# Passing 32 by 32 blocks through DRAM, and reordering VectorE and ScalarE, in a two-layer graph kernel

**Profiler page.** The page is one execution under the profiler, slowest core; times in us unless marked ns, Lnnn a source line. Parts: engine busy times, 40 slices in busy tenths (PEclk is TensorE's granted clock), DMA queues, the critical chain, the costliest instruction groups (busy, mean ns, idle before and its releaser), DMA issues.

```text
span 445.6 us, 7813 instructions
## 1 busy us (share of the span) xinstructions
PE 422.4 (95%) x2576; PEld 373.1 (84%) x2576; DVE 355.5 (80%) x918; ACT 288.2 (65%) x597; POOL 213.1 (48%) x306
## 2 busy tenths in 40 slices
PE   8999999899899998999999999999999999899994
PEld 6897978789788797987879788797988889789894
DVE  4978877788778878787888778878877878778886
ACT  4776567575665847667675765866667676664673
POOL 3283472725627265392634728265392635722211
PEclk9999999999999999999999999999999999999998
DMA  8801312514225151331424225152341425020102
GB/s 269 286 11 54 121 55 61 145 57 124 93 59 176 31 159 60 107 119 41 151 68 126 92 55 182 31 159 60 84 141 43 152 68 158 13 63 31 49 0 96
DMA packets 33656, 42.86 MB, mean 96 GB/s; under 512 B 5328, under 2 KB 20944, under 8 KB 33616
## 3 DMA queue, kind: packets, MB, share of 16 engines
q1 hardware_dynamic: 33040, 41.84, 30.5%
q10 hardware_dynamic: 576, 0.52, 0.4%
HBM read 26.61 MB, written 8.39 MB: 79 GB/s over the span
## 4 chain that ended last, share of the span: by engine, by line
DVE 25%; SPq 20%; ACT 17%; POOL 13%; DMA 11%; issue 8%; PE 3%; DVEq 1%; ACTq 0%; POOLq 0%
SPq L268 18%; DMA adj<-in_adj_t 9%; POOL adj_l L988 7%; ACT x L613 6%; POOL x_l L981 4%; DVE x1s L821 4%; DVE wgt L911 3%; DVE y_l L816 3%; ACT x_abs L588 3%; DVE u L737 2%; DVE stats L743 2%; ACT wgt_h L660 2%; SPq L243 2%; DVE v_l L879 2%; DVE x1t_l L794 2%
## 5 line engine op out<-in xcount | busy, mean ns | idle before, releaser
L1029 POOL TENSOR_TENSOR x1b<-x,bv 128x256 f32<-128x256 f32 x64 | 45.2, 740 | 131.4 <-DVE wgt_l L885 130.2
L988 POOL TENSOR_TENSOR adj_l<-adj,adj_h 128x256 fp32r<-128x256 f32 x112 | 79.2, 743 | 0.0
L475 PE MATMUL psum<-v_h,wgt_h 128*128 128x258 f32 x240 | 69.6, 290 | 3.0 <-DVE wgt_l L885 3.0
L475 PE MATMUL psum<-v_l,wgt_h 128*128 128x258 f32 x240 | 67.7, 282 | 0.0
L475 PE MATMUL psum<-v_h,wgt_l 128*128 128x258 f32 x240 | 67.7, 282 | 0.0
L613 ACT ACTIVATE x<-r,shift,mrstd 128x256 f32<-128x256 f32 x60 | 31.6, 591 | 43.1 <-DVE shift L808 43.1
L579 ACT ACTIVATE adj_h<-adj 128x512 fp32r<-128x512 f32 x64 | 39.7, 632 | 28.9 <-DMA adj<-in_adj_t 28.4
L382 PE MATMUL psum<-x1t_h,y_h 128*128 128x512 f32 x120 | 47.8, 398 | 10.3 <-DVE y_l L816 10.2
L475 PEld LDWEIGHTS psum<-v_h,wgt_h 128*128 128x128 f32 x240 | 45.4, 189 | 7.8 <-issue 5.7
L981 POOL TENSOR_TENSOR x_l<-xin,x_h 128x256 fp32r<-128x256 f32 x56 | 39.7, 741 | 23.1 <-DVE x1t_l L794 16.9
L660 ACT ACTIVATE wgt_h<-wgt 128x512 fp32r<-128x512 f32 x60 | 37.6, 627 | 20.1 <-DVE wgt L911 20.1
(11 more groups left out here) (121 smaller groups left out, 1159.9 us busy)
## 6 DMA issues: line engine op xcount, KB each, us to landing
adj<-in_adj_t SPq DMA_DIRECT2D x64, 256.0 KB, 5.1
xin<-in_x SPq DMA_DIRECT2D x15, 512.0 KB, 3.2
out<-yout SPq DMA_DIRECT2D x15, 512.0 KB, 6.1
x1t_f<-x1s SPq DMA_DIRECT2D x224, 32.0 KB, 1.9
xin<-in_x ACTq DMA_DIRECT2D x4, 128.0 KB, 5.8
wq_f<-in_wq_bq SPq DMA_DIRECT2D x1, 258.0 KB, 5.8
wgt<-in_w SPq DMA_DIRECT2D x1, 256.0 KB, 5.4
wgt<-in_wk SPq DMA_DIRECT2D x1, 256.0 KB, 5.6
```

The costliest lines, as they stand in the source:

```text
L475: last = nc.tensor.matmul(psum[:, q_bank(m)[q], 0:VCOLS], st[:, k, q * P:(q + 1) * P], mv[:, k, :], start=(k == 0 and n == 0), stop=(k == ...
L988: last = nc.gpsimd.tensor_tensor(adj_l[:, k, cols], adj[:, m % RING, k, cols], as32(adj_h[:, k, cols]), ALU.subtract)
L1029: last = nc.gpsimd.tensor_tensor(x1b[:, m % 2, k, :], x1[:, k, :], bv[:, :], ALU.add)
```

**Starting point.**

| profiled execution | value |
|---|---|
| time of this execution | 447.39 us |
| span in the trace | 445.6 us |
| PE busy | 422.4 us (95%) |
| DVE busy | 355.5 us (80%) |
| ACT busy | 288.2 us (65%) |
| POOL busy | 213.1 us (48%) |
| share of the last-ended chain: DVE, SPq, ACT | 25%, 20%, 17% |
| share of the chain on the squares' DMA issues (SPq L268) | 18% |

**Computes.**

```python
t   = adj @ x
x1  = layernorm(x + relu(t @ kernel) * mask)      # mask: rows of x that are not all zero
q, k, v = x1 @ Wq.T + bq, x1 @ Wk.T + bk, x1 @ Wv.T + bv
w   = adj * exp(q @ k.T)
x2  = layernorm(x1 + (w / w.sum(axis=2)) @ v)
```

**Patch.** The squares of `x1s` are stored in DRAM by one DMA, and four loads bring them back turned, each one 32 partitions wide; two of the four adjacency loads of the turn are issued between the store and the loads. VectorE adds the input of both halves, and takes the statistics of all four blocks, at the end of the turn before; variance, deviation and shift of the first normalisation are made for four blocks at once. The transpose of squares moves behind the first weighting. On ScalarE, `scale_x1` is spread over the first two exponentials, and `sum_x` goes behind the splits of `t` and `x1t`.

```diff
+        turned_dram = nc.dram_tensor("turned", (P, SQUARES * BLOCKS * SQUARE), f32, kind="Internal").ap()
...
-            def move_squares(m):
+            def store_squares(m):
                 reach(sp, x1s_out, m - 1, 1, 1)
+                sp.dma_start(turned_dram[:, :], x1s[:, :, :, :].rearrange("p c k j -> p (c k j)")
+                             ).then_inc(x1s_stored, 16)
+
+            def load_turned(m):
+                sp.wait_ge(x1s_stored, 16 * m)
                 reach(sp, x1tl_out, m - 1, 2, 2)
-                for g in range(GROUPS):
-                    for b in range(GROUPS):
-                        sp.dma_start(x1t_f[b * SQUARE:(b + 1) * SQUARE, :, g * P:(g + 1) * P],
-                                     x1s[g * SQUARE:(g + 1) * SQUARE, b::GROUPS, :, :].rearrange("p c k j -> p c (k j)")
-                                     ).then_inc(x1t_moved, 16)
+                for b in range(GROUPS):
+                    sp.dma_start(x1t_f[b * SQUARE:(b + 1) * SQUARE, :, :].rearrange("i c (g n) -> i c g n", g=GROUPS),
+                                 turned_dram.rearrange("(g i) (c b n) -> b i c g n", g=GROUPS, b=GROUPS, n=P)[b]
+                                 ).then_inc(x1t_moved, 16)
...
-                if exists(m) and is_moved(m + 1):
-                    move_squares(m + 1)
-                if exists(m + 1) and exists(m + 3):
-
-                    for k in range(BLOCKS):
-                        reach(sp, wgt_out, m, 4, k + 1)
-                        load_adj(m + 3, k)
+                moved = exists(m) and is_moved(m + 1)
+                if moved:
+                    store_squares(m + 1)
+                for half in range(2):
+                    if moved and half == 1:
+                        load_turned(m + 1)
+                    if exists(m + 1) and exists(m + 3):
+
+                        for k in (2 * half, 2 * half + 1):
+                            reach(sp, wgt_out, m, 4, k + 1)
+                            load_adj(m + 3, k)
...
             # ScalarE
-                if after:
+                if after and not now:
                     scale_x1(m + 1, 0)
                     scale_x1(m + 1, 1)
...
                 elif now:
                     for k in range(BLOCKS):
+                        if after and k < 2:
+                            scale_x1(m + 1, k)
                         reach(act, s_mm, m, 4, k + 1)
                         nc.scalar.activation(wgt[:, k, :], psum[:, s_bank(m)[k], :], ACT.Exp,
...
                 if later:
                     split_t(m + 2, 0)
-                    if m + 2 > 1:
-                        sum_x(m + 2)
                     split_t(m + 2, 1)
                 if after and not is_last(m + 1):
                     split_x1t(m + 1)
-                if is_first(m + 1):
+                if later and not is_first(m + 2):
                     sum_x(m + 2)
...
             # VectorE, turn(m)
                 if now:
                     split_y(m, 0)
                 if after:
-                    add_input(m + 1, 1)
+                    find_first_variance(m + 1)
                 if now:
                     split_y(m, 1)
-                if after:
-                    find_first_variance(m + 1, 0)
-                    first_statistics(m + 1, 1)
-                    find_first_variance(m + 1, 1)
-                if finish:
-                    find_variance(m - 1, 1)
-                if after:
-                    normalise_first(m + 1, 0)
-                    normalise_first(m + 1, 1)
-                if finish:
-                    find_shift(m - 1, 1)
                 if now:
                     # c_key: two small additions
...
-                    if is_moved(m + 1):
-                        turn_squares(m + 1)
+                if finish:
+                    find_variance(m - 1, 1)
+                if after:
+                    normalise_first(m + 1)
+                if now:
                     # v_l: two subtractions
...
+                if finish:
+                    find_shift(m - 1, 1)
...
                         nc.vector.tensor_tensor(wgt[:, k, :], wgt[:, k, :], adj[:, m % RING, k, :],
                                                 ALU.mult).then_inc(wgt_out, 1)
+                        if k == 0 and is_moved(m + 1):
+                            turn_squares(m + 1)
                         if k:
                             split_weights(k - 1)
...
                 if later:
                     add_input(m + 2, 0)
-                    first_statistics(m + 2, 0)
+                    add_input(m + 2, 1)
+                    first_statistics(m + 2)
```

More of the change, by code:

```diff
@@ L133, in build @@
         x1t_mm, x1th_out, x1tl_out = sem("x1t_mm"), sem("x1th_out"), sem("x1tl_out")
-        x1s_out, x1t_moved = sem("x1s_out"), sem("x1t_moved")
+        x1s_out, x1s_stored, x1t_moved = sem("x1s_out"), sem("x1s_stored"), sem("x1t_moved")
         y_mm, yh_out, yl_out = sem("y_mm"), sem("yh_out"), sem("yl_out")
@@ L605, in scale_x1 @@
             def scale_x1(m, half):
-                reach(act, shift1_out, m, 2, half + 1)
+                reach(act, shift1_out, m, 1, 1)
                 if half == 0 and exists(m - 1):
@@ L618, in split_x1t @@
                     if is_moved(m):
-                        act.wait_ge(x1t_moved, 16 * GROUPS * GROUPS * m)
+                        act.wait_ge(x1t_moved, 16 * GROUPS * m)
                     else:
@@ L775, in add_input, with first_statistics, find_first_variance @@
                                                ALU.max, ALU.add).then_inc(r_out, 1)
-            def first_statistics(m, half):
-                reach(dve, r_out, m, 2, half + 1)
-                for k in (2 * half, 2 * half + 1):
+            def first_statistics(m):
+                reach(dve, r_out, m, 2, 2)
+                for k in range(BLOCKS):
                     nc.vector.bn_stats(stats1[:, k, :], r[:, k, :])
                 dve.drain()
-                for k in (2 * half, 2 * half + 1):
+                for k in range(BLOCKS):
                     last = nc.vector.bn_aggr(mv1[:, k, :], stats1[:, k, :])
                 last.then_inc(mv1_out, 1)
[L786 to L789, removed]
+            def find_first_variance(m):
+                reach(dve, mv1_out, m, 1, 1)
+                nc.vector.tensor_scalar(var1[:, :], mv1[:, :, 1], EPS, None, ALU.add).then_inc(var1_out, 1)
             def split_x1t(m):
@@ L795, in split_x1t, with normalise_first @@
                                             ALU.subtract).then_inc(x1tl_out, 1)
[L797 to L805, removed]
+            def normalise_first(m):
+                reach(dve, xsum_out, m, 1, 1)
+                reach(dve, x1b_out, m - 1, 1, 1)
+                reach(dve, rstd1_out, m, 1, 1)
+                nc.vector.scalar_tensor_tensor(mrstd1[:, :], x_sum[:, :], 0.0, rstd1[:, :],
                                                ALU.is_gt, ALU.mult).then_inc(mrstd1_out, 1)
-                reach(dve, mrstd1_out, m, 2, half + 1)
-                nc.vector.scalar_tensor_tensor(shift1[:, blocks], mv1[:, blocks, 0], -1.0, mrstd1[:, blocks],
+                reach(dve, mrstd1_out, m, 1, 1)
+                nc.vector.scalar_tensor_tensor(shift1[:, :], mv1[:, :, 0], -1.0, mrstd1[:, :],
                                                ALU.mult, ALU.mult).then_inc(shift1_out, 1)
-                for k in dve_part(m, half):
-                    nc.vector.tensor_scalar(x1[:, k, :], r[:, k, :], mv1[:, k, 0:1], mrstd1[:, k:k + 1],
-                                            ALU.subtract, ALU.mult).then_inc(x1_out, 1)
+                for half in range(2):
+                    for k in dve_part(m, half):
+                        nc.vector.tensor_scalar(x1[:, k, :], r[:, k, :], mv1[:, k, 0:1], mrstd1[:, k:k + 1],
+                                                ALU.subtract, ALU.mult).then_inc(x1_out, 1)
             def split_y(m, fo):
@@ L1005, in find_deviation_of, with find_first_deviation @@
                                         ALU.pow).then_inc(rstd2_out, 1)
[L1007 to L1011, removed]
+            def find_first_deviation(m):
+                reach(pool, var1_out, m, 1, 1)
+                nc.gpsimd.tensor_tensor(rstd1[:, :], var1[:, :], neg_half[:, :], ALU.pow).then_inc(rstd1_out, 1)
             for k in range(BLOCKS):
@@ L1036, in turn @@
                 if exists(m + 1):
-                    find_first_deviation(m + 1, 0)
-                    find_first_deviation(m + 1, 1)
+                    find_first_deviation(m + 1)
                 if exists(m - 1) and not is_last(m - 1):
```

**Effect.** New time over old: 0.9593, so faster.

Four runs after the change have a median of 429.12 us (425.17 to 429.76) against 446.89 us of four runs before; the ratio is 0.9593, with a 95% interval of 0.952 to 0.9667. The profiled execution took 425.17 us, the quickest of the four, with a span of 423.3 us.

What follows compares the result with a forecast made beforehand. The prediction took TensorE, busy 95% of the span, to bound the kernel. Regaining 10 to 11 us of its 14.8 us of waits, plus 3 us from restarted stages, was to give 432 us, range 423 to 445.

Steps and rivals of the forecast that it cites:

- TensorE sets the pace, being busy 95% of the span: Whole kernel before: TensorE was taken as the bound, with only its own steady-state gaps, 14.8 us, left to win.
- The addition between the two halves of `y_l` makes the scores wait: VectorE's 0.68 us addition at L772 causes the 10.2 us wait; moving it saves about 0.5 of 0.85 us per wait.
- The three waits, 14.8 us, can be added up: TensorE's waits for `y_l` (10.2 us), `wgt_l` (3.0) and the exponentials (1.6); 10 to 11 us of their total counted as gain.
- Scaling half of `x1` ahead of the first exponential, and `sum_x` away from `t_h`, bring the other waits down: On ScalarE the exponential comes about 1 us earlier; waits for `wgt_l` (3.0 us) and the exponentials (1.6 us) mostly vanish.
- The path of the moved blocks stays off the end: Squares through DRAM to `x1t_h`: ready slightly earlier than now, though squares come about 0.5 us later, so not limiting.
- The new path takes 10 to 11 us from the squares to their arrival: Store 6.1 us to landing, then four loads, an estimated 2.5 us of issue and 2 us of landing.
- The store lands 5 us later behind two adjacency loads: Shared queues make TensorE wait about 2 us for `x1t_h` in each of fourteen turns: 475 us; chance of over 1% slower 0.16.
- 3 us more because a restarted stage runs its first product slower: On TensorE, fewer waits mean fewer slow first products after a restart: 3 us gained beyond the waits themselves.
- The sum of 14 us: Whole kernel: forecast gain from 10 to 11 us of TensorE's waits and 3 us from slower first products after restarts.

**Why the time was forecast rightly and its reasons were partly wrong.**

**The main cause.** A ring is a chain of instructions, each released by the one before it, that comes back to the same instruction one turn later. A turn of the kernel before was bound by two rings that both close without TensorE, one of 26.9 us or more and one of 26.5 us, while TensorE by itself needs about 25 us (24.95 us a turn in a kernel in which it holds 88% of the chain that ended last). The change shortens both: the path through DRAM cuts the first, the new order of ScalarE and VectorE the second. The turn fell from 26.84 to 25.15 us, and the time from 446.89 to 429.12 us. Neither part does it alone: with the path through DRAM alone the kernel took 444.3 us. With the new order and the sixteen moves it took 469.67 us, because that order makes a third ring, of the moves and `sum_x`, which lasts 28.5 us there. A kernel with the DRAM path and only the reorder around the exponentials took 420.71 us.

**The first ring**, in the chain of waits of the kernel before (start, us, what):

```profile
200.08 1.26 DVE x1s L821
...
201.35 0.59 SPq L268
...
212.71 0.59 SPq L243
...
214.30 5.04 DMA adj<-in_adj_t
...
219.90 0.68 ACT y_h L644
...
220.61 0.75 DVE y_l L816
221.36 0.60 DVE r L772
221.96 0.66 DVE y_l L816
...
224.82 2.09 ACT x L613 x4
...
227.00 1.26 DVE x1s L821
```

The squares are made at 200.08 us; sixteen issues hold the queue until 212.7; only then do the adjacency loads go out, the last landing at 219.34. `adj_h` stands ahead of `y_h` in ScalarE's program, so `y_h` waits for that load although TensorE had the first half of `y` done at 218.4 (its two last products start at 217.77 and last 0.62 us). From `y_h` the ring runs over `y_l`, the statistics and the scaling to the next squares at 227.00: 26.9 us, the turn. With a fourth adjacency buffer, so that the loads precede the unchanged moves, the wait for `y_l` vanished just as with the path through DRAM, and the time was 444.62 us. Seven of the thirteen turns of the kernel before run through an adjacency load like this one, and they last 26.9 to 27.8 us.

The Trainium skill's page "DMA: Bandwidth & Descriptors", section "Rules for kernel authors", advises merging many small transfers into a large one and says that below 64 KB mostly overhead is paid. The trace agrees: the 32 KB moves took about 0.6 us of the queue each, and four loads and a store of the same data took 2.54 and 0.33 us together.

**The second ring** is in the same chain; five of the other turns run through it:

```profile
254.05 1.25 DVE x1s L821
...
262.38 1.59 ACT x_abs L588 x8
...
270.20 2.84 POOL x_l L981 x4
...
280.58 1.25 DVE x1s L821
```

It goes from the squares over `v_l`, the weights, `sum_x` (`x_abs`) and the attention's sums to `x1t_l`, then over GpSimd's `x_l` and `adj_l` and the scaling to the next squares: 26.5 us. With the path through DRAM and `sum_x` taken out of it alone, the turn was 25.17 us and the time 428.0 us.

**Point by point.**

- "TensorE sets the pace, being busy 95% of the span": wrong for the kernel before. TensorE holds 3% of the chain that ended last there, and the two rings set the turn. Its gaps could be won back, but only by shortening both rings.
- "The addition between the two halves of `y_l` makes the scores wait": wrong, and this was the largest term of the sum. With the addition put back in its old place in the changed kernel no such wait returned, and the time was 422.44 us. The addition is in the first ring, but the wait came from `y_h`, held up by the late adjacency. The wait went, as forecast, for another reason.
- "The three waits, 14.8 us, can be added up": wrong for single parts of the change. When the 10.2 us wait for `y_l` alone was removed, TensorE's wait for the exponentials grew from 1.6 to 10.3 us, because the second ring left the turn only 0.3 us shorter (26.55 us against 26.84). The sum held for the whole change, since it cut both rings: the waits fell to 0.8 us.
- "Scaling half of `x1` ahead of the first exponential, and `sum_x` away from `t_h`, bring the other waits down": right, with the path through DRAM beside it. With that path and `sum_x` moved alone the kernel took 428.0 us; with that path and the order around the exponentials alone 420.71 us.
- "The path of the moved blocks stays off the end": not so. TensorE did not wait for `x1t_h`, which starts 3.3 us ahead of it. But the way through DRAM is part of a ring over `sum_x`, GpSimd and the scaling that sets the turn of the kernel after: the store and the loads in flight hold 12% of the chain that ended last, and ten of the thirteen turns lasted the time from the transpose to `x1t_h` (9.2 to 11.2 us) and 15.1 us more. The step also gave the new path no worth, and it is half of the cause. With the new order the old moves set a turn of 28.5 us.
- "The new path takes 10 to 11 us from the squares to their arrival": a little high, by two errors that partly cancel. From the end of the transpose to `x1t_h` 7.4 to 9.9 us passed. The store took 2.9 us to land, not the forecast 6.1, and the loads 3.3, not 2.
- "The store lands 5 us later behind two adjacency loads", the way to be slower: this did not happen, and TensorE had no wait for `x1t_h`.
- "3 us more because a restarted stage runs its first product slower": the groups of products just behind the three waits took 69.6, 47.8 and 47.5 us before and 68.2, 47.0 and 46.7 us after, 3.0 us less together. All of TensorE's busy time fell by 8.8 us (422.4 to 413.6); where the rest of that comes from is not shown.
- The sum of 14 us was close to the 17.8 us between the medians, in part by luck. In the profiled executions the waits gave 14.0 us where 10 to 11 were counted, and the span fell by 22.3 us. The sum was a count of what TensorE could regain, and not an account of what freed it: its largest term was the addition, of which no gain showed.

**What stays open.** The kernel with the path through DRAM and only the order around the exponentials is faster (ratio 0.9398, 0.9363 to 0.9433) than the whole change (0.9593, 0.952 to 0.9667). In the whole change `sum_x` follows `x1t_h` and stands with 1.6 us in the ring of the squares, and TensorE holds only 40% of its last-ended chain, against 88%. But the place of `sum_x` does not by itself explain the difference. The kernel with the addition put back has `sum_x` in that same place, and its profiled execution took 421.63 us with TensorE at 88% of the chain; its four runs spread from 421.49 to 427.42 us, those of the whole change from 425.17 to 429.76. In both, the turns in which `x1t_h` starts over 10.5 us after the transpose of squares are the longest or among them (25.7 to 26.3 us); there are four such turns in the whole change and three with the addition back. What makes that way longer in one turn than in the next is open, and the whole change with `sum_x` in its old place was not run.

**What to carry to other kernels.**

When TensorE's gaps name a wait, follow the chain of waits round a whole turn until it comes back to where it began: the length of that ring is what the turn costs, and the distance to the next longest ring, or to what the busiest engine needs, is all that shortening it can win. Here cutting one of two rings of nearly the same length won 0.4%, and cutting both 4 to 6%. A new order can also make a ring of its own, as `sum_x` behind the moves did, at 5% more time. A queue that issues in program order belongs in such a ring: look at what stands behind a run of small transfers in it, not only at what they carry.

**What the runs showed of the hardware that was not expected.**

The way out to DRAM and back, with one store and four loads, was quicker than moving the same squares inside the chip's buffers with sixteen DMAs: from the transpose to `x1t_h` it took 8.7 to 11.2 us over the fourteen turns, against 12.7 to 14.2 us, though the bytes that the DMAs moved rose from 42.86 to 50.17 MB. Most of the longer time is issue: the sixteen moves held the queue for 11.31 us. A turned load of 128 KB held it for about 0.6 us, as long as a move of 32 KB, while the store of 512 KB in whole rows held it for 0.33 us. Fewer moves inside the buffers were not tried.

The Trainium skill's page "DMA: Bandwidth & Descriptors", section "Anatomy of one DMA — SWDGE (gpsimd) path", gives about 2 us fixed for a DMA on that path, most of it the receipt of the last write, and warns that the delay is longest when the target is HBM. The store of the squares into DRAM, issued by SyncE and so not on that path, landed after 2.9 us (median) with its 512 KB; the stores of the output, also 512 KB into DRAM from SyncE, took 5.3 us in the same kernel. Why the two differ is not shown here.
